# Phi's second half issued ahead of group 1's xT, squares and loads of x moved, and VectorE adding the second output bias

## The chip, the cores and the metric

The kernel runs on one core of one Trainium2 chip. Its time is the time of one execution on the device, in microseconds (us). The kernel before took 241.14 us (median of three runs, 240.82 to 241.6). All times at which something happens are microseconds from the start of the profiled span.

## The reference

`x` is (2, 2048, 512) in float32, with two batches. Each batch has a context of 77 keys and a mask of the keys. The block is a cross-attention and a feed-forward part, each with a layer norm ahead of it and a residual around it:

```python
Q, K, V = layernorm(x) @ Wq + bq, ctx @ Wk + bk, ctx @ Wv + bv
scores  = where(mask, Q @ K.T / sqrt(512), -1e9)       # the kernel folds Wq into the keys
x2      = x + softmax(scores) @ V @ Wo + bo
h       = layernorm(x2)
real    = h @ cos(theta + theta_noise)                 # 512 x 512
imag    = h @ sin(phi + phi_noise)                     # 512 x 512
out     = x2 + sqrt(real * real + imag * imag)
```

## The kernel before

The 4096 rows are eight groups of 512, each of four tiles of 128 rows; even groups belong to the first batch and odd groups to the second. The program is written out by hand: each engine has its own order of work, and semaphores tie the orders together. SP's order holds nearly all DMA issues, so a DMA goes out only when everything ahead of it on SP has gone out.

*Before the groups.* TensorE multiplies the keys (`kT`), folds Wq into them (`a_keys`), makes the values (`vT`) and multiplies these by Wo: `project_values(b, k)` adds up `vw` for batch b, in `prep[0]` for the first batch and in `pT_bank` for the second. The output bias is added there, since the probabilities of a row add up to 1: VectorE adds `bo_rows` for the first batch (L1283), while TensorE adds it for the second by a matmul of a row of ones with one row of the bias (L638), after which ScalarE copies the bank to `vw[:, 1, :]` (L981). ScalarE then squares `vw` (L984); two matmuls (L779, L780) add the energies of `a_keys` and `vw` over partitions; VectorE reads them (`vw_norm`, L1301, and `a_norm`, L1305), GpSimd makes scales of them, and ScalarE and VectorE write `vw` as two float16 parts (`vw_stack`, `vw_lo`, L1314) that three DMAs stack.

The feed-forward weights are made at the same time. theta and phi come in halves (`load_theta`, `load_phi`); phi's noise is added by a DMA that GpSimd issues once the half is there (`add_noise`, L408). Each half goes through `turns_of` (ScalarE), `reduce_angle` (VectorE, L1106), `sine` (ScalarE), `high_half_of_sine` (ScalarE) and `low_half_of_sine` (VectorE, L1113), which gives the float16 pair `w_hi`, `w_lo`.

*A group.* The scores of a group go through a softmax (`logits_of`, `top_of`, `exps`, `high_probs`, `low_probs`), a DMA transposes the probabilities (`pT`), TensorE attends (`attend_first` in group 0, `attend` later, L576 and L578), VectorE adds the residual (`residual`, L1192) and takes the statistics. GpSimd makes the reciprocal deviation with a power; in group 0 VectorE normalises (`normal_first`), later ScalarE does (`high_half`, L909). The rows `h` are split into two float16 parts (L903 or L913 on ScalarE, `low_half` L1223 on VectorE), a DMA transposes them (`transpose_h`, `hT`), and `feed` or `feed_first` gives the real and the imaginary product, each of twelve matmuls of 128x512 a tile (L600, L601, L602). In group 0 `feed_first(j, part, half)` gives one half of a product; each tile has one bank, so the real part is squared by `square_first(j, 0)` before the imaginary part goes into it. `square_first` and `square` run on ScalarE, `add_squares_first` and `add_squares` on VectorE, then `roots` on ScalarE and `finish` on VectorE, and SP stores the group. `keep_busy(n)` (L563) is n matmuls on zeros that nobody reads.

*Later groups of x.* From group 3 on the scores come from a float16 split of x, scaled by `bound_of_x` (GpSimd, after `stats_of_x` and `mean_of_x` on VectorE) and transposed by DMA (`transpose_x`); `factor_of_x` gives the factor back. `step(n)` of each engine holds group n's products beside the attention of group n + 1 and the scores of group n + 2. x(6) and x(7) go into the buffers of x(0) and x(1): SP's `step` loads x(n + 5) in steps 1 and 2.

The changed places are the order of loads on SP, SP's `step`, TensorE's list from `project_values(1, 1)` to `feed_first(0, 0, 1)`, and the lists of ScalarE and VectorE for group 0.

Of the kernel before, what the change touches and what calls it, by code (L numbers as in the profile page):

```python
# [38 lines left out]
ALU = mybir.AluOpType  # L39
# [6 lines left out]
CH = DIM // P  # L46
TILES = 4
# [24 lines left out]
def build(nc, x, xT, ctxT, mask, Wk, WqT, Wv, Wo, bq, bk, bv, bo, theta, theta_noise, phi, phi_noise, out):  # L72
    with ExitStack() as ctx:
# [187 lines left out]
        def _(sp):  # L261
            def load_x(m):
                sp.dma_start(x_of[m][:, :, :], x[m % 2, m // 2]).then_inc(x_loaded[m], 16)
# [9 lines left out]
            def load_phi(half):  # L273
                cols_ = slice(HALF * half, HALF * half + HALF)
                sp.dma_start(angle_w[1][:, cols_], phi[:, cols_]).then_inc(ld_phi[half], 16)
# [20 lines left out]
            load_theta(2)  # L296
            load_theta(3)
            load_phi(0)
            sp.wait_ge(scores_mm, 1)
            load_xT(1, 0)  # L300
            load_phi(1)

            def transpose_h(m, tiles):

# [20 lines left out]
            def step(n):  # L325

                if n < LAST:
                    if n > 1:
                        sp.wait_ge(att_mm, TILES * (n + 1))
                    transpose_probs(n + 1)  # L330
                if n == 1:
                    sp.wait_ge(scores_mm, 3)
                    transpose_x(3, [0, 1, 2, 3])
                else:
                    transpose_h(n, [2])
                    if n + 2 < GROUPS:
                        transpose_x(n + 2, [2, 3])
                transpose_h(n, [3])
                if n in (1, 2):
                    sp.wait_ge(x2_made, TILES * n)  # L340
                    load_x(n + 5)
                sp.wait_ge(result_made, n)
                sp.dma_start(out[(n - 1) % 2, (n - 1) // 2], result[:, :, :]).then_inc(stored, 16)
                if n < LAST:
                    transpose_h(n + 1, [0])
                if n + 3 < GROUPS:
                    sp.wait_ge(scores_mm, n + 3)
                    transpose_x(n + 3, [0])
                if n < LAST:
                    transpose_h(n + 1, [1])  # L350
                if n + 3 < GROUPS:
                    transpose_x(n + 3, [1])
# [161 lines left out]
        def _(pe):  # L514
# [46 lines left out]
            def keep_busy(n):  # L561
                for _ in range(n):
                    nc.tensor.matmul(re_bank[1][:, :], warm[:, 0:P], warm[:, :], start=True, stop=True)  # L563
# [66 lines left out]
            def project_values(b, k):  # L630

                bank_ = pT_bank if b else prep[0]
                pe.wait_ge(vT_ready, k + 1)
                last = nc.tensor.matmul(bank_[0:KEYS, :], vT[:, k, KEYS * b:KEYS * b + KEYS], wo[:, k, :],
                                        start=(k == 0), stop=(k == CH - 1 and b == 0))
                if k == CH - 1:
                    if b == 1:
                        last = nc.tensor.matmul(bank_[0:KEYS, :], ones[0:1, 0:KEYS], bo_rows[0:1, :],  # L638
                                                start=False, stop=True)
                    last.then_inc(vw_mm, 1)  # L640

            def score(m, batch, i):
# [127 lines left out]
            project_values(1, 1)  # L770
            attend_first(2)
            project_values(1, 2)
            pe.wait_ge(ld_bo, 16)
            project_values(1, 3)
            scores(1, 1)
            keep_busy(3)
            pe.wait_ge(key_norm_made, 1)
            pe.wait_ge(a_energy_made, 1)
            nc.tensor.matmul(pT_bank[:, 1:2], ones[:, :], a_energy[:, :], start=True, stop=True).then_inc(a_norm_mm, 1)  # L779
            nc.tensor.matmul(pT_bank[:, 0:1], ones[0:KEYS, :], key_norm[:, :], start=True, stop=True).then_inc(vw_norm_mm, 1)  # L780
            attend_first(3)
            feed_first(0, 0, 0)
            keep_busy(2)
            feed_first(0, 0, 1)
            feed_first(1, 0, 0)
            feed_first(1, 0, 1)
# [34 lines left out]
        def _(act):  # L821
# [155 lines left out]
            high_first(0)  # L977
            high_half_of_sine(0, 1)
            turns_of(1, 0)
            act.wait_ge(vw_mm, 2)  # L980
            nc.scalar.activation(vw[:, 1, :], pT_bank[0:KEYS, :], ACT.Copy).then_inc(vw_ready, 1)  # L981
            high_first(1)
            act.wait_ge(vw_ready, 2)
            nc.scalar.activation(vw_squares[:, :, :], vw[:, :, :], ACT.Square, accum_out=key_norm[:, :]).then_inc(key_norm_made, 1)  # L984
# [1 line left out]
            turns_of(1, 1)  # L986
            sine(1, 0)
            high_half_of_sine(1, 0)
            act.wait_ge(vw_scale_made, 1)
            nc.scalar.activation(vw_stack[0][0:KEYS, :, :], vw[:, :, :], ACT.Copy,  # L990
                                 scale=vw_scale[0:KEYS, 0:1]).then_inc(vw_hi_ready, 1)
            sine(1, 1)
            square_first(0, 0)
            high_half_of_sine(1, 1)
            exps(1)
            high_probs(1)
# [7 lines left out]
            square_first(3, 0)  # L1004
            high_half(1, 1)
            square_first(1, 1)
            high_half(1, 2)
            square_first(2, 1)

            def step(n):  # L1010

# [55 lines left out]
        def _(dve):  # L1067
# [225 lines left out]
            low_half(0, 0)  # L1293
            stats_and_mean(0, 2)
            normal_first(1)
            low_half_of_sine(0, 0)
            normal_first(2)
            low_half(0, 1)
            reduce_angle(1, 0)
            dve.wait_ge(vw_norm_mm, 1)  # L1300
            nc.vector.tensor_scalar(vw_norm[:, :], pT_bank[:, 0:1], TINY, None, ALU.max).then_inc(vw_norm_read, 1)  # L1301
            low_half_of_sine(0, 1)
            low_half(0, 2)
            dve.wait_ge(a_norm_mm, 1)
            nc.vector.tensor_scalar(a_norm[:, :], pT_bank[:, 1:2].to_broadcast([P, TILES]), TINY, None,  # L1305
# [14 lines left out]
            softmax_total(1)  # L1320
            normal_first(3)
            low_half(0, 3)
            stats_of_x(2, [0])
            stats_of_x(2, [1])
            dve.wait_ge(a_hi_made, 1)
# [18 lines left out]
            top_of(2)  # L1344
            stats_of_x(3, [2])
            residual(1, 3)
            add_squares_first(0)
            low_half(1, 2)
            add_squares_first(1)
            stats_of_x(3, [3])  # L1350
# [165 lines left out]
```

## Time and profile before

| | before |
| --- | --- |
| median of three runs | 241.14 us |
| lowest and highest | 240.82, 241.6 us |
| the profiled execution | 240.95 us |
| its span, first to last instruction | 239.1 us |
| instructions | 4118 |
| TensorE, VectorE, ScalarE, GpSimd busy | 96%, 77%, 66%, 35% |
| HBM read and written | 20.42 MB, 8.39 MB |

In the profile PE is TensorE's matmuls, PEld its loads of the stationary operand, DVE VectorE, ACT ScalarE, POOL GpSimd, and SP the engine that issues most DMAs; SPq is SP issuing one. L600 is line 600 of the kernel. A row such as `h_split<-h` names what is written and what is read. Matmuls are pipelined: the recorded duration of one is longer than the distance to the next, so starts are the better measure. The duration of a DMA is the time from its issue to its landing.

### The profile page before, as it was taken

How to read it: one execution, taken by the hardware profiler on the slowest of the kernel's cores; microseconds unless marked ns; L12 is line 12 of the kernel's file. 1: busy time of each engine (PE TensorE's matmuls, PEld its weight loads, DVE VectorE, ACT ScalarE, POOL GpSimd, SP SyncE). 2: the span in 40 equal slices, each digit the busy share in tenths (PEclk: the TensorE clock that was granted, in tenths of full speed). 3: DMA queues.
4: the chain of work that ended last, by engine and by line, in shares of the span. 5: the costliest groups of instructions: out<-in, count | busy, mean ns of one | idle time of the engine just before them, and what ended most of it. 6: DMA issues, size and time to landing. Idle time of an engine off the chain costs nothing.

```text
span 239.1 us, 4118 instructions
## 1 busy us (share of the span) xinstructions
PE 230.0 (96%) x1342; PEld 123.1 (51%) x1342; DVE 183.3 (77%) x363; ACT 158.1 (66%) x275; POOL 84.7 (35%) x188
## 2 busy tenths in 40 slices
PE   6999899999999998999999999999999999999992
PEld 2899437448634453455445544554455444444472
DVE  1776899996899989799978997799739672946543
ACT  2322777973367876995699469946991699166633
POOL 1002066720446385407532652264306140614000
PEclk9999999999999999999999999999999999999999
DMA  6999989999667897899579448835693344323532
GB/s 188 392 418 391 384 279 181 121 355 215 251 123 227 170 314 156 155 143 364 112 138 171 173 90 140 168 153 111 133 175 132 88 90 88 153 66 75 170 154 88
DMA packets 69935, 44.82 MB, mean 187 GB/s; under 512 B 63670, under 2 KB 63926, under 8 KB 67485
## 3 DMA queue, kind: packets, MB, share of 16 engines
q1 hardware_dynamic: 68965, 43.37, 67.0%
q0 software_dynamic: 288, 1.05, 2.6%
q10 hardware_dynamic: 664, 0.18, 0.4%
q8 instruction: 8, 0.13, 0.2%
q14 instruction: 10, 0.08, 0.1%
HBM read 20.42 MB, written 8.39 MB: 120 GB/s over the span
## 4 chain that ended last, share of the span: by engine, by line
PE 45%; DVE 15%; DMA 10%; SPq 9%; POOL 7%; ACT 6%; issue 6%; POOLq 0%; DVEq 0%; ACTq 0%
PE re L600 5%; PE re L601 5%; PE re L602 5%; DMA angle_w<-in_phi 5%; PE im L601 4%; PE im L600 4%; PE im L602 4%; SPq L278 3%; PE im L676 3%; PE im L678 3%; PE im L680 3%; PE score_bank L663 3%; DMA wo<-in_x 2%; DVE h_split L1223 2%; DVE stats L1198 2%
## 5 line engine op out<-in xcount | busy, mean ns | idle before, releaser
L452 POOL TENSOR_TENSOR veps<-mv,eps 128x1 f32<-128x1 f32 x28 | 17.7, 631 | 67.5 <-DVE mv L1205 67.5
L909 ACT ACTIVATE h<-x,shift,rstd 128x512 f32<-128x512 f32 x20 | 16.2, 812 | 35.7 <-POOL shift L459 35.7
L663 PE MATMUL score_bank<-a_split,angle_w 128*128 128x77 f16 x240 | 37.8, 199 | 0.1
L600 PE MATMUL re<-w_hi,hT 128*128 128x512 f16 x96 | 36.4, 379 | 0.7 <-DMA hT<-h_split 0.7
L602 PE MATMUL re<-w_hi,hT 128*128 128x512 f16 x96 | 36.4, 379 | 0.0
L601 PE MATMUL re<-w_lo,hT 128*128 128x512 f16 x96 | 36.4, 379 | 0.0
L1223 DVE SCALAR_TENSOR_TENSOR h_split<-h,h_split 128x512 f16<-128x512 f32 x32 | 21.9, 684 | 14.4 <-ACT h_split L913 13.6
L600 PE MATMUL im<-w_hi,hT 128*128 128x512 f16 x84 | 31.8, 379 | 0.6 <-ACT sq_im L929 0.6
L602 PE MATMUL im<-w_hi,hT 128*128 128x512 f16 x84 | 31.8, 379 | 0.0
L601 PE MATMUL im<-w_lo,hT 128*128 128x512 f16 x84 | 31.8, 379 | 0.0
L663 PEld LDWEIGHTS score_bank<-a_split,angle_w 128*128 128x128 f16 x240 | 22.3, 98 | 9.3 <-issue 0.5
L1244 DVE TENSOR_TENSOR wk<-sq_re,sq_im 128x512 f32<-128x512 f32 x27 | 18.6, 689 | 4.7 <-ACT sq_im L935 3.3
L456 POOL TENSOR_TENSOR rstd<-veps,minus_half 128x1 f32<-128x1 f32 x28 | 18.5, 662 | 0.0
L913 ACT ACTIVATE h_split<-h 128x512 f16<-128x512 f32 x28 | 17.7, 631 | 0.9
L1192 DVE SCALAR_TENSOR_TENSOR x<-att,inv_total,xb 128x512 f32<-128x512 f32 x16 | 11.9, 741 | 7.4 <-PE att L578 7.4
L1198 DVE BATCH_NORM_STATS2 stats<-x 128x6 f32<-128x512 f32 x24 | 16.6, 691 | 0.5
L935 ACT ACTIVATE sq_im<-im 128x512 f32<-128x512 f32 x28 | 16.4, 584 | 0.0
L600 PEld LDWEIGHTS re<-w_hi,hT 128*128 128x128 f16 x96 | 9.4, 98 | 13.1 <-issue 1.2
L935 ACT ACTIVATE sq_re<-re 128x512 f32<-128x512 f32 x27 | 15.6, 579 | 0.0
L602 PEld LDWEIGHTS re<-w_hi,hT 128*128 128x128 f16 x96 | 9.4, 98 | 11.3
L601 PEld LDWEIGHTS re<-w_lo,hT 128*128 128x128 f16 x96 | 9.4, 98 | 11.2 <-issue 0.3
L600 PEld LDWEIGHTS im<-w_hi,hT 128*128 128x128 f16 x84 | 8.2, 98 | 10.8 <-issue 1.1
(222 smaller groups left out, 532.7 us busy)
## 6 DMA issues: line engine op xcount, KB each, us to landing
out_rows<-wv SPq DMA_DIRECT2D x7, 1024.0 KB, 3.9
xTb<-in_xT SPq DMA_DIRECT2D x3, 1024.0 KB, 9.2
xb<-in_x SPq DMA_DIRECT2D x3, 1024.0 KB, 6.2
wk<-in_Wk SPq DMA_DIRECT2D x2, 512.0 KB, 5.4
wqT<-in_WqT SPq DMA_DIRECT2D x4, 256.0 KB, 7.1
wv<-in_Wv SPq DMA_DIRECT2D x1, 1024.0 KB, 12.9
wo<-in_Wo SPq DMA_DIRECT2D x1, 1024.0 KB, 15.6
xb<-in_x SPq DMA_DIRECT2D x4, 256.0 KB, 15.9
```

Source lines behind the costliest of these rows:

```text
L452: nc.gpsimd.tensor_tensor(veps2[:, j:j + 1], mv2[:, j, 1:2], eps[:, 0:1], ALU.add).then_inc(eps2_added, 1)
L456: nc.gpsimd.tensor_tensor(rstd2[:, j:j + 1], veps2[:, j:j + 1], minus_half[:, 0:1], ALU.pow).then_inc(rstd2_made, 1)
L600: nc.tensor.matmul(bank_[:, :], hT[j][:, 0, k, :], w_hi[part][:, k, :], start=(k == 0), stop=False)
L601: nc.tensor.matmul(bank_[:, :], hT[j][:, 0, k, :], w_lo[part][:, k, :], start=False, stop=False)
L602: last = nc.tensor.matmul(bank_[:, :], hT[j][:, 1, k, :], w_hi[part][:, k, :], start=False, stop=(k == CH - 1))
L663: last = nc.tensor.matmul(score_bank[:, KEYS * tile:KEYS * tile + KEYS], xnT[:, tile, term // 2, k, :], a_split[term % 2][:, k, KEYS * bat ...
L909: nc.scalar.activation(h[j % 2][:, :], x2_of[m][:, j, :], ACT.Identity, bias=shift2[:, j:j + 1], scale=rstd2[:, j:j + 1]).then_inc(h_made, 1)
L913: nc.scalar.activation(h_split[j][:, 0, :], h[j % 2][:, :], ACT.Copy, scale=H_SCALE).then_inc(hi_made, 1)
L935: nc.scalar.activation((sq_re, sq_im)[part][j % 2][:, :], (re_bank, im_bank)[part][j % 2][:, :], ACT.Square, scale=UNSCALE).then_inc((re_s ...
L1198: nc.vector.bn_stats(stats2[:, j, :], x2_of[m][:, j, :]).then_inc(stats2_made, 1)
L1223: nc.vector.scalar_tensor_tensor(out=h_split[j][:, 1, :], in0=h[j % 2][:, :], scalar=H_SCALE, in1=h_split[j][:, 0, :], op0=ALU.mult, op1=A ...
L1244: nc.vector.tensor_tensor(power[:, j, :], sq_re[j % 2][:, :], sq_im[j % 2][:, :], ALU.add).then_inc(power_made, 1)
```

## The change

SP issues the second half of phi ahead of the wait for the first scores and of `xT(1, 0)`, and loads x(6) and x(7) one step later. TensorE no longer adds the bias of the second batch nor waits for it; the five matmuls on zeros between the scores of group 1 and `feed_first(0, 0, 1)` are gone; `attend_first(3)` and `feed_first(0, 0, 0)` stand ahead of the two norm matmuls. VectorE adds the bias while it moves `vw` of the second batch out of PSUM, behind `normal_first(1)`, and ScalarE loses its copy. VectorE makes the low half of theta's second half ahead of `reduce_angle(1, 0)`, and adds the squares of tile 0 ahead of the statistics of x(2). ScalarE squares tile 0's real part ahead of the stacked values and tile 2's imaginary part ahead of `high_half(1, 2)`.

```diff
@@ SP @@
             load_phi(0)
+            load_phi(1)
             sp.wait_ge(scores_mm, 1)
             load_xT(1, 0)
-            load_phi(1)
...
-                if n in (1, 2):
-                    sp.wait_ge(x2_made, TILES * n)
-                    load_x(n + 5)
+                if n in (2, 3):
+                    sp.wait_ge(x2_made, TILES * (n - 1))
+                    load_x(n + 4)
@@ TensorE @@
                 last = nc.tensor.matmul(bank_[0:KEYS, :], vT[:, k, KEYS * b:KEYS * b + KEYS], wo[:, k, :],
-                                        start=(k == 0), stop=(k == CH - 1 and b == 0))
+                                        start=(k == 0), stop=(k == CH - 1))
                 if k == CH - 1:
-                    if b == 1:
-                        last = nc.tensor.matmul(bank_[0:KEYS, :], ones[0:1, 0:KEYS], bo_rows[0:1, :],
-                                                start=False, stop=True)
                     last.then_inc(vw_mm, 1)
...
             project_values(1, 2)
-            pe.wait_ge(ld_bo, 16)
             project_values(1, 3)
             scores(1, 1)
-            keep_busy(3)
+            attend_first(3)
+            feed_first(0, 0, 0)
             pe.wait_ge(key_norm_made, 1)
             pe.wait_ge(a_energy_made, 1)
             nc.tensor.matmul(pT_bank[:, 1:2], ones[:, :], a_energy[:, :], start=True, stop=True).then_inc(a_norm_mm, 1)
             nc.tensor.matmul(pT_bank[:, 0:1], ones[0:KEYS, :], key_norm[:, :], start=True, stop=True).then_inc(vw_norm_mm, 1)
-            attend_first(3)
-            feed_first(0, 0, 0)
-            keep_busy(2)
             feed_first(0, 0, 1)
@@ ScalarE @@
             turns_of(1, 0)
-            act.wait_ge(vw_mm, 2)
-            nc.scalar.activation(vw[:, 1, :], pT_bank[0:KEYS, :], ACT.Copy).then_inc(vw_ready, 1)
             high_first(1)
...
             high_half_of_sine(1, 0)
+            square_first(0, 0)
             act.wait_ge(vw_scale_made, 1)
             nc.scalar.activation(vw_stack[0][0:KEYS, :, :], vw[:, :, :], ACT.Copy,
                                  scale=vw_scale[0:KEYS, 0:1]).then_inc(vw_hi_ready, 1)
             sine(1, 1)
-            square_first(0, 0)
             high_half_of_sine(1, 1)
...
             square_first(1, 1)
+            square_first(2, 1)
             high_half(1, 2)
-            square_first(2, 1)
@@ VectorE @@
             normal_first(1)
+            dve.wait_ge(vw_mm, 2)
+            nc.vector.tensor_tensor(vw[:, 1, :], pT_bank[0:KEYS, :], bo_rows[:, :], ALU.add).then_inc(vw_ready, 1)
             low_half_of_sine(0, 0)
             normal_first(2)
             low_half(0, 1)
+            low_half_of_sine(0, 1)
             reduce_angle(1, 0)
             dve.wait_ge(vw_norm_mm, 1)
             nc.vector.tensor_scalar(vw_norm[:, :], pT_bank[:, 0:1], TINY, None, ALU.max).then_inc(vw_norm_read, 1)
-            low_half_of_sine(0, 1)
             low_half(0, 2)
...
             low_half(0, 3)
+            add_squares_first(0)
             stats_of_x(2, [0])
...
             residual(1, 3)
-            add_squares_first(0)
             low_half(1, 2)
             add_squares_first(1)
```

## Rows read from the trace of the kernel before

**Rows 1.** The page: busy time of each engine, and the granted clock by slice.

```profile
PE 230.0 (96%) x1342; PEld 123.1 (51%) x1342; DVE 183.3 (77%) x363; ACT 158.1 (66%) x275; POOL 84.7 (35%) x188
...
PEclk9999999999999999999999999999999999999999
```

**Rows 2.** TensorE's timeline: start us, us, instruction, and the idle time before it.

```profile
36.30 1.08 PE L638 MATMUL pT_bank<-bo_rows,ones 1*77 1x512 f32 x2
37.30 3.80 PE L556 MATMUL score_bank<-a_keys,xTb 128*128 128x77 f32 x32
40.94 0.81 PE L563 MATMUL re<-warm 128*128 128x512 f16 x3
41.58 0.31 PE L779 MATMUL pT_bank<-a_energy,ones 128*128 128x1 f32 x2
...
41.98 1.10 PE L569 MATMUL att<-vw,probsT 77*128 77x512 f32 x2
42.92 0.38 PE L600 MATMUL re<-w_hi,hT 128*128 128x512 f16 x1
...
44.22 0.59 PE L563 MATMUL re<-warm 128*128 128x512 f16 x2
...
72.04 0.38 PE L600 MATMUL im<-w_hi,hT 128*128 128x512 f16 x1 [0.61 <-ACT sq_im L929]
...
94.70 0.39 PE L600 MATMUL re<-w_hi,hT 128*128 128x512 f16 x1 [0.67 <-DMA hT<-h_split]
```

**Rows 3.** The chain that ended last: start us, us, what.

```profile
56.50 5.17 DMA wo<-in_x
...
73.51 0.56 POOL veps L421
...
90.85 3.72 DMA hT<-h_split
```

**Rows 4.** TensorE's timeline of weight loads.

```profile
42.56 0.10 PEld L600 LDWEIGHTS re<-w_hi,hT 128*128 128x128 f16 x1 [0.30 <-DMA hT<-h_split]
...
57.64 0.10 PEld L576 LDWEIGHTS att<-vw_stack,pT 128*128 128x128 f16 x1
```

**Rows 5.** DMA issues at 37.71, 44.6 and 52.90: count, us to landing.

```profile
hT<-h_split SPq DMA_TRANSPOSE x1, 4.8
...
hT<-h_split SPq DMA_TRANSPOSE x1, 3.1
...
pT<-p_split SPq DMA_TRANSPOSE x1, 4.7
```

**Rows 6.** VectorE's timeline.

```profile
29.21 0.69 DVE L1283 TENSOR_TENSOR vw<-re,bo_rows 77x512 f32<-77x512 f32 x1
...
38.78 1.22 DVE L1113 SCALAR_TENSOR_TENSOR w_lo<-angle_n,w_hi 128x1024 f16<-128x1024 f32 x1
40.45 0.55 DVE L1218 TENSOR_SCALAR h<-x,mv,rstd 128x512 f32<-128x512 f32 x1 [0.44 <-POOL rstd L447]
...
42.71 1.22 DVE L1113 SCALAR_TENSOR_TENSOR w_lo<-angle_n,w_hi 128x1024 f16<-128x1024 f32 x1
...
56.44 1.29 DVE L1122 BATCH_NORM_STATS2 stats<-wqT 128x6 f32<-128x512 f32 x2 [1.32 <-DMA wqT<-in_x]
...
70.52 0.69 DVE L1237 TENSOR_TENSOR wk<-wk,sq_im 128x512 f32<-128x512 f32 x1
```

**Rows 7.** ScalarE's timeline.

```profile
42.83 1.05 ACT L872 ACTIVATE angle_n<-angle_w 128x1024 f32<-128x1024 f32 x1
...
69.00 0.81 ACT L909 ACTIVATE h<-x,shift,rstd 128x512 f32<-128x512 f32 x1 [1.21 <-POOL shift L459]
```

**Rows 8.** DMA queues from 40 to 41 us: packets, MB, share of 16 engines.

```profile
q0 software_dynamic: 52, 0.18, 91.4%
q1 hardware_dynamic: 77, 0.02, 9.3%
```

**Rows 9.** The first matmuls of the run: duration ns min/median/max, first and last start us.

```profile
L519 PE MATMUL att<-warm x11: 379/608/634, 1.2 to 4.7; 128*128 128x512 f16 x11
```

## The prediction

> **What bounds the kernel now.** I read the engine table and the 40 slices first, then TensorE's timeline, the chain of work that ended last, the timelines of the other engines between 35 and 95 us, and last the DMA issues. In the table TensorE is busy for 230.0 of 239.1 us [rows 1], so the end moves only where TensorE waits or works less. After 30 us its timeline marks two waits: 0.61 us before L600 at 72.04 (feed(1, 0, 1), for a square of ScalarE) and 0.67 us before L600 at 94.70 (feed(2, 0, 0), for a transposed hT) [rows 2]. From 94.70 to the end of the bulk TensorE stands still for nothing, so what the change is worth is how far it moves the matmul at 94.70.
>
> That matmul is released by a chain, not by TensorE. From 35 us on the chain runs through VectorE and GpSimd, to low_half(0, 3) and its transpose at 55.21, the load of x(3) at 56.50 behind that on SP's queue, stats_of_x(3), bound_of_x(3) at 73.51, finish(0) at 85.05 and the transpose of h(2, 0) at 90.85 [rows 3]. TensorE itself reaches feed(2, 0, 0) at 94.70 - 0.67 = 94.03, so it trails the chain by very little: both have to become shorter before the end comes nearer.
>
> A second thing to see: TensorE's stream from 40.9 us is filled with matmuls on zeros (L563) that stand where it would wait. The weight load of feed_first(0, 0, 0) waits at 42.56 for hT(0, 0), and L576 of attend(1, 1, 0) loads at 57.64, when its pT has just landed (issued 52.90, 4.7 us) [rows 4, 5]. Work taken out ahead of such a point only makes the wait longer.
>
> **The change part by part.** *TensorE, 36 to 46 us.* Removed: the bias matmul, 37.30 - 36.30 = 1.00 us, three warm matmuls, 41.58 - 40.94 = 0.64, and two more, 44.65 - 44.22 = 0.43: 2.07 us [rows 2]. The scores then start at 36.30 and end at 39.94, attend_first(3) takes 42.92 - 41.98 = 0.94 and ends at 40.88. hT(0, 0) is still issued at 37.71 and took 4.8 us [rows 5], so feed_first(0, 0, 0) starts at 42.9 as before, after some 1.7 us of idleness. It lasts 44.22 - 42.92 = 1.30; the two norm matmuls, now behind it, take 41.98 - 41.58 = 0.40, and feed_first(0, 0, 1) starts at 44.62 in place of 44.65. Of the 2.07 us 0.03 is left. Its w_lo is there: low_half_of_sine(0, 1) ends near 42.8.
>
> *VectorE.* It gets the addition of the bias, which reads PSUM and a row tile as L1283 does: 29.82 - 29.21 = 0.61 us from start to start, 0.69 by its record; between 0.5 and 0.7 I take 0.61. It stands ahead of low_half_of_sine(0, 0), and in front of normal_first(2) there is a hole of 40.45 - (38.78 + 1.13) = 0.54 us [rows 6], so 0.07 us is left. Next, low_half_of_sine(0, 1), 43.84 - 42.71 = 1.13 us, moves ahead of reduce_angle(1, 0), which starts at 41.51 + 0.07 + 1.13 = 42.71. ScalarE's sine(1, 0) needs that: it started at 42.83 and now starts at 43.96, 1.13 us later [rows 6, 7]. Behind it stand, without a hole, high_half_of_sine(1, 0), the stacked values, sine(1, 1), square_first(0, 0) and high_half_of_sine(1, 1) (47.34); their sum is the same in the new order. The copy of vw that ScalarE loses (39.33, 0.57 us) lies ahead of this wait and gives nothing back.
>
> The added wait: vw_norm on VectorE read its norm at 42.64. The norm matmuls now end after 44.62, so VectorE, which is there at 42.71 + 1.13 = 43.84, stands until about 44.75: 0.9 us, with low_half(0, 2), reduce_angle(1, 1) and all else of VectorE behind it. Were hT(0, 0) to land after the 3.1 us of the transpose at 44.6 [rows 5], nothing would be waited for; were it later than 4.8, the wait grows by the same. I take 0.9, by the row of this very transfer. VectorE and ScalarE are then both about 1.0 us late at low_half_of_sine(1, 1) (48.78); the delays lie beside each other and do not add. (With no wait at vw_norm ScalarE alone holds it 0.75 us back.)
>
> How the transposes share the engines is a row: between 40 and 41 us the software queue (phi's noise) sent 52 packets at 91.4% and the transposes 77 small ones at 9.3% [rows 8]. "DMA: Bandwidth & Descriptors" of the Trainium skill, section "Queues, rings and completion order", says that each engine goes round the queues packet by packet, which would give small packets this little beside large ones; the trace agrees. By that rule noise that is issued about 1.1 us earlier drains earlier, hT(0, 0) lands some 0.5 us sooner as an estimate, and the sum below would be 240.9.
>
> *From 50 to 62 us.* vw_lo, its two DMAs and the transpose of the probabilities shift by 0.95: pT is issued at 53.85 and lands at 58.55, and TensorE, which arrives at 57.64, stands 0.9 us at attend(1, 1, 0). low_half(0, 3) shifts by 1.0, and with it the transpose at 55.21 and the load of x(3) at 56.50, whose 5.17 us ended VectorE's wait at 61.69: that becomes 62.7. add_squares_first(0), now ahead of the statistics of x(2), lies in VectorE's idle 1.32 us before 56.44 [rows 6]. Uncovered it would cost 0.6 there, but the wait for x(3) takes up to 1.0.
>
> *From 62 to 95 us.* VectorE works nearly without a hole from 61.69 to the mean of x(3), and add_squares_first(0) at 70.52 stood in it: 71.12 - 70.52 = 0.60 us less [rows 6]. bound_of_x(3) is 1.0 - 0.6 = 0.4 late, and so are shift, roots(0), finish(0) and the issue at 90.85. square_first(2, 1) goes ahead of high_half(1, 2), into ScalarE's idle 1.21 us before 69.00 [rows 7], and no longer waits for that addition at 71.30: TensorE's 0.61 us at 72.04 goes. TensorE reaches feed(2, 0, 0) at 94.03 + 0.9 - 0.61 = 94.3.
>
> *Loads.* x(6) goes from 84.09 to about 107, x(7) from 106.39 to about 130 (a step of 23.9 us). x(6) is wanted about 127.8 (the statistics of x(5) at 103.88 and one step), so 15 us stay after a landing of 5.8. Without it the store at 87.37 (6.3 us, against 4.4 at 110.56) is out of the way, and the transpose of 90.85 falls from 3.72 us towards the 3.1 of an unhindered one [rows 3, 5]; 0.2 of that I leave to the store: -0.4. phi's second half ahead of xT(1, 0): they landed 14.1 and 13.3 us after issue, together by 35.9; xT comes last now, at about 35.9 for scores at 36.30. If it is late, the 1.7 us of idleness behind it cover it. The noise is issued up to 1.1 us earlier; its reader, turns_of(1, 1), leads to sine(1, 0), which waits for VectorE.
>
> *Sum.* Transpose of h(2, 0): +0.4 - 0.4 = 0.0, at 94.57; TensorE at 94.3; so feed(2, 0, 0) stays at 94.7. The profiled execution took 240.95 us (span 239.1 and 1.85 around it), 0.19 under the median 241.14: forecast 241.1. With 0 to 1.3 for the wait at vw_norm and 3.1 to 3.7 for the transpose its own range is 240.6 to 241.8.
>
> **Rivals.** *The delay is swallowed by the loads* (faster). x(3) lands where it did, since its 5.17 us were spent in crowded queues and pT's 4.7 could be 3.1 [rows 5]. Then the chain loses 0.6 + 0.4 = 1.0 and TensorE 0.61: feed(2, 0, 0) at 93.7, the end at 240.1. Against it: SP issues the load only after the late low_half(0, 3).
>
> *TensorE's savings arrive in full* (faster): 2.07 + 0.61 + 0.67 = 3.35, 237.8. Against it stand the landings at 42.56 and 57.64 [rows 4].
>
> *The whole second lateness stays* (slower). The additions moved out at 70.52 give nothing, because ScalarE's h(1, 2), 1.0 late, ends VectorE's next step, and finish(0) is 1.0 late: 94.57 + 1.0 or a little more, 242.1. It decides once VectorE is over 1.7 us late at x(3), or ends that stretch by a wait. For it: low_half(1, 2) waits on ScalarE's half. Against it: that half was ready at 70.47, 0.65 before 71.12.
>
> *The clock falls in the new gap* (slower). The granted clock is at its full level, 2.4 GHz, in all slices, and 1.13 us of idleness at 5.1 us did not change that; but the first matmuls of the run, after an idle start, took 608 ns in place of 379 [rows 1, 9]. At that price the six of feed_first(0, 0, 0) cost 6 x 0.23 = 1.4 more, the norms come 1.4 later, and as VectorE's lateness goes through to the end: 242.5. "TensorE: Matmul & The Clock Gate" of the Trainium skill, section "HAM oscillation — how this bites in real kernels", speaks against taking the filling matmuls out: gaps between groups of matmuls can put the clock back to half. This trace shows no such fall.
>
> **Numbers.** Forecast 0.49; loads swallow it 0.27; savings in full 0.05; lateness stays 0.13; clock 0.06. A measurement here tells about 0.3%, 0.72 us, from no change. Faster: most of 0.27, 0.05 and a little of the forecast's low side: 0.33. Slower: 0.13 + 0.06 + 0.01 = 0.20. Same: 0.47. The range reaches from 239.7, below the first rival, to 242.5.
>
> **What would show it.** Right: TensorE idle before feed_first(0, 0, 0) at 42 to 43 us and before attend(1, 1, 0); sine(1, 0) near 44.0; VectorE waiting for the norm; no wait for the square near 72; feed(2, 0, 0) at 94.3 to 95.2, released by hT, with a transpose near 3.3 us. Wrong: hT(0, 0) landing before 41.5, statistics of x(3) not later than 61.7, matmuls longer than 379 ns after the gap, or a new TensorE wait after 95 us.

## The result, and the profile after

The changed kernel takes 241.9 us (median of 20 runs, 241.2 to 242.8); the kernel before, timed beside it on the same chip, 240.96 us. The ratio is 1.0048, 95% interval 1.0034 to 1.0061: slower by half a per cent, where no change was forecast at 241.1 us. The profiled execution took 241.83 us, 240.0 of it the span, against 240.95 and 239.1 before: +0.9 us. The readings below follow these 0.9 us through this one pair of executions.

The page of the changed kernel does not show where: TensorE loses the bias matmul and keeps its busy share, and the granted clock stands at the full level in every slice, as in [rows 1].

```profile
PE 229.8 (96%) x1335; PEld 122.5 (51%) x1335; DVE 183.7 (77%) x364; ACT 157.7 (66%) x274; POOL 83.4 (35%) x188
...
PEclk9999999999999999999999999999999999999999
```

The first reading is VectorE's timeline of the changed kernel (start us, us, instruction, idle time before it and its releaser). It answers [rows 6].

```profile
38.89 0.68 DVE L1289 TENSOR_TENSOR vw<-pT_bank,bo_rows 77x512 f32<-77x512 f32 x1
39.49 1.21 DVE L1105 SCALAR_TENSOR_TENSOR w_lo<-angle_n,w_hi 128x1024 f16<-128x1024 f32 x1
41.15 0.55 DVE L1210 TENSOR_SCALAR h<-x,mv,rstd 128x512 f32<-128x512 f32 x1 [0.45 <-POOL rstd L447]
...
43.34 1.22 DVE L1098 SCALAR_TENSOR_TENSOR angle_w<-angle_w,turns 128x1024 f32<-128x1024 f32 x1
44.48 0.15 DVE L1296 TENSOR_SCALAR vw_norm<-pT_bank 128x1 f32<-128x1 f32 x1
...
63.73 0.69 DVE L1114 BATCH_NORM_STATS2 stats<-wo 128x6 f32<-128x512 f32 x1 [1.05 <-DMA wo<-in_x]
...
74.33 0.38 DVE L1128 BATCH_NORM_AGGREGATE mv<-stats 128x2 f32<-128x6 f32 x4
```

See the hole in front of normal_first(2) (L1210). It was 0.44 us by the record in [rows 6] and is 0.45 us now, with 0.6 us of new work ahead of it. The addition (L1289) did not fill the hole; it pushed low_half_of_sine(0, 0), the hole and all behind it back. normal_first(2) starts at 41.15 in place of 40.45. This execution is 0.12 late at normal_first(0) already (35.11 for 34.99), so 0.58 us is the addition's.

The reason stands in GpSimd's timeline. It computes the power (L447) that normal_first(2) waits for, first in the kernel before, then in the changed one:

```profile
38.99 1.42 POOL L447 TENSOR_TENSOR rstd<-veps,minus_half 128x1 f32<-128x1 f32 x1
```

```profile
36.83 0.57 POOL L447 TENSOR_TENSOR rstd<-veps,minus_half 128x1 f32<-128x1 f32 x1
39.10 2.01 POOL L447 TENSOR_TENSOR rstd<-veps,minus_half 128x1 f32<-128x1 f32 x1
```

The same instruction on 128 numbers took 0.57 us just before, and then 1.42 and 2.01. It ends at 40.41 before and at 41.11 after, each time 0.41 us behind the end of VectorE's low_half_of_sine(0, 0) (38.78 + 1.22 = 40.00, 39.49 + 1.21 = 40.70). This reads as GpSimd being held until VectorE's long instruction is over, so that the hole begins where that instruction ends; two experiments below take the instruction away from the power.

From there ScalarE is late as well: sine(1, 0) starts at 44.60 (42.83 in [rows 7]) and the split probabilities at 53.12, which were at 51.21. The chain of waits of the changed kernel has the power in it, and the load of x(3) that the delay ends in; it answers [rows 3]:

```profile
39.10 2.02 POOL rstd L447
...
58.14 5.58 DMA wo<-in_x
```

That load was issued at 56.50 and took 5.17 us [rows 3]; now it is 1.64 later and takes 0.41 more. Statistics of x(3) come 2.04 later (63.73 for 61.69), the mean of x(3) 1.28 later (74.33 for 73.05) and the transpose of h(2, 0) 1.27 later (issued at 92.12).

TensorE's timeline of the changed kernel, answering [rows 2]:

```profile
41.99 0.39 PE L600 MATMUL re<-w_hi,hT 128*128 128x512 f16 x1 [0.86 <-DMA hT<-h_split]
...
45.82 0.39 PE L600 MATMUL re<-w_hi,hT 128*128 128x512 f16 x1 [0.71 <-DMA hT<-h_split]
...
51.61 0.39 PE L600 MATMUL re<-w_hi,hT 128*128 128x512 f16 x1 [0.43 <-DVE w_lo L1105]
...
70.44 0.38 PE L600 MATMUL re<-w_hi,hT 128*128 128x512 f16 x1 [0.93 <-DMA hT<-h_split]
...
81.98 0.20 PE L660 MATMUL score_bank<-a_split,angle_w 128*128 128x77 f16 x1 [0.37 <-DMA angle_w<-angle_n]
...
95.31 0.39 PE L600 MATMUL re<-w_hi,hT 128*128 128x512 f16 x1
```

The waits at 72.04 and 94.70 are gone, and five others have come. feed(2, 0, 0) starts at 95.31 in place of 94.70. At 92.12 the same matmul of an attend is 1.28 later than before; 0.67 of that is taken up by the wait that stood at 94.70, and 0.61 stays to 211 us, with nothing in between.

The last part lies after 211 us, in work that the change does not touch. VectorE's timeline, first of the kernel before, then of the changed one: statistics of a tile of x2, then the addition of two squares.

```profile
211.53 0.69 DVE L1198 BATCH_NORM_STATS2 stats<-x 128x6 f32<-128x512 f32 x1
214.36 0.69 DVE L1244 TENSOR_TENSOR wk<-sq_re,sq_im 128x512 f32<-128x512 f32 x1 [2.14 <-ACT sq_im L935]
```

```profile
212.13 0.69 DVE L1190 BATCH_NORM_STATS2 stats<-x 128x6 f32<-128x512 f32 x1
215.31 0.69 DVE L1236 TENSOR_TENSOR wk<-sq_re,sq_im 128x512 f32<-128x512 f32 x1 [2.49 <-ACT sq_re L929]
```

The statistics are 0.60 late, as TensorE is. The addition starts 2.83 us after them before and 3.18 us after them now. Of these 0.35 us 0.29 reach the end: VectorE's last addition is 0.90 late (237.24 for 236.34), that is 0.61 + 0.29.

Single executions lie apart by as much. In the fourteen traces read here normal_first(0) starts between 34.82 and 35.73 us; and in a kernel further below that has only one VectorE instruction more, at 1 us, it starts 0.36 us later than in the kernel before, but feed(2, 0, 0) 0.39 earlier. So the medians carry the loss; how its tenths are shared out up to 95 us rests on one pair of executions.

### The profile page after: what moved, and what is told of

It is laid out like the page before. It is cut to its first block, busy times and chain, and to the rows that moved or that the text cites. A ratio compares the mean times of both kernels' runs of the same rounds, so it can differ in the third digit from the quotient of the medians.

```text
span 240.0 us, 4103 instructions
## 1 busy us (share of the span) xinstructions
PE 229.8 (96%) x1335; PEld 122.5 (51%) x1335; DVE 183.7 (77%) x364; ACT 157.7 (66%) x274; POOL 83.4 (35%) x188
## 3 DMA queue, kind: packets, MB, share of 16 engines
q0 software_dynamic: 288, 1.05, 2.5%
## 4 chain that ended last, share of the span: by engine, by line
PE 50%; DMA 12%; DVE 12%; ACT 9%; POOL 8%; SPq 4%; issue 3%; POOLq 0%; ACTq 0%; DVEq 0%
DMA angle_n<-in_theta_noise 7%; PE re L600 5%; PE re L601 5%; PE re L602 5%; PE im L600 4%; PE im L601 4%; PE im L602 4%; PE score_bank L660 4%; PE im L675 3%; PE im L673 3%; PE im L677 3%; DMA wo<-in_x 2%; PE re L677 2%; PE re L675 2%; PE re L673 2%
## 5 line engine op out<-in xcount | busy, mean ns | idle before, releaser
L600 PE MATMUL im<-w_hi,hT 128*128 128x512 f16 x84 | 31.8, 379 | 0.0
L602 PE MATMUL im<-w_hi,hT 128*128 128x512 f16 x84 | 31.8, 379 | 0.0
L456 POOL TENSOR_TENSOR rstd<-veps,minus_half 128x1 f32<-128x1 f32 x28 | 18.0, 644 | 0.0
L677 PE MATMUL im<-w_hi,hT 128*128 128x512 f16 x36 | 13.7, 380 | 0.0
```

The source lines that it names most:

```text
L456: nc.gpsimd.tensor_tensor(rstd2[:, j:j + 1], veps2[:, j:j + 1], minus_half[:, 0:1], ALU.pow).then_inc(rstd2_made, 1)
L600: nc.tensor.matmul(bank_[:, :], hT[j][:, 0, k, :], w_hi[part][:, k, :], start=(k == 0), stop=False)
L602: last = nc.tensor.matmul(bank_[:, :], hT[j][:, 1, k, :], w_hi[part][:, k, :], start=False, stop=(k == CH - 1))
L677: last = nc.tensor.matmul(bank_[:, :], hT[j][:, 1, k, :], w_hi[part][:, k, :], start=False, stop=(k == CH - 1))
```

## Experiments

The change was taken apart into the squares' moves, the loads, phi's order, the bias addition and the new order round the norms. Phi's order alone was not run. What the traces show of it is the transpose of h(0, 0): it landed after 4.1 to 4.5 us in the five kernels with phi's new order, and after 4.4 to 6.5 in the nine without, in eight of these after 4.8 or more. The kernel before was timed beside each set; ratios are to it.

**The squares' moves alone.**

```
 VectorE   low_half(0, 3)
+          add_squares_first(0)
...
           residual(1, 3)
-          add_squares_first(0)
 ScalarE   square_first(1, 1)
+          square_first(2, 1)
           high_half(1, 2)
-          square_first(2, 1)
```

> The kernel before with only the squares moved: add_squares_first(0) ahead of the statistics of x(2), square_first(2, 1) ahead of high_half(1, 2). Theory A (the delay of the whole change is made by VectorE and ScalarE before 50 us, this part only gives back): TensorE's wait of 0.61 us near 72 goes, the mean of x(3) comes 0.6 earlier (72.4 to 72.6), feed(2, 0, 0) starts 0.5 to 0.7 earlier, time 240.3 to 240.6. Theory B (these moves themselves hold the statistics of x(2) up, or give nothing): feed(2, 0, 0) at 94.7 or later, time 241.0 or more.

240.09 us, ratio 0.9964 (0.9944 to 0.9984). TensorE's timeline:

```profile
93.44 0.39 PE L600 MATMUL re<-w_hi,hT 128*128 128x512 f16 x1
```

feed(2, 0, 0) is 1.26 earlier than in [rows 2], without a wait. The mean of x(3) is 0.60 earlier (72.45), as the prediction had it; 0.17 of both is the earlier start of this execution (34.82 for 34.99 at normal_first(0)). And the transpose of h(2, 0) lands after 3.1 us, not 3.72 [rows 3], although the load of x(6) still stands ahead of it (83.48). The gain is a little more than expected. This part is the only gain found in the change, and the kernel with it alone beats both others.

**The loads of x(6) and x(7) alone**, each one step later (issued at 106.25 for 84.09 and at 129.85 for 106.39).

```
-                if n in (1, 2):
-                    sp.wait_ge(x2_made, TILES * n)
-                    load_x(n + 5)
+                if n in (2, 3):
+                    sp.wait_ge(x2_made, TILES * (n - 1))
+                    load_x(n + 4)
```

> The kernel before with only x(6) and x(7) loaded one step later. Theory A (these loads cost nothing and free the transpose of h(2, 0)): that transpose takes 3.1 to 3.4 us in place of 3.72, feed(2, 0, 0) starts 0.2 to 0.5 earlier, time 240.5 to 240.9. Theory B (the later loads collide with the transposes and stores of steps 2 and 3): a new wait of TensorE between 106 and 140 us, time 241.3 or more.

240.83 us, ratio 1.0002 (0.9982 to 1.0022). h(2, 0) is transposed in 3.0 us and feed(2, 0, 0) starts at 93.92 without a wait in the profiled execution, yet the median does not move. Over all fourteen traces the transpose does go with the load: it took 3.0 or 3.1 us in the six kernels that load x(6) later, and TensorE waited for it in none; it took 3.0 to 3.7 us in the eight that load x(6) at the old place, and TensorE waited 0.24 to 0.74 us for it in five. So theory A's step is borne out and its gain is not; the interval leaves room for 0.4 us.

**The bias addition on VectorE alone.**

```
 VectorE   normal_first(1)
+          dve.wait_ge(vw_mm, 2)
+          nc.vector.tensor_tensor(vw[:, 1, :], pT_bank[0:KEYS, :], bo_rows[:, :], ALU.add).then_inc(vw_ready, 1)
           low_half_of_sine(0, 0)
...
 ScalarE
-          act.wait_ge(vw_mm, 2)
-          nc.scalar.activation(vw[:, 1, :], pT_bank[0:KEYS, :], ACT.Copy).then_inc(vw_ready, 1)
...
 TensorE
-                        last = nc.tensor.matmul(bank_[0:KEYS, :], ones[0:1, 0:KEYS], bo_rows[0:1, :],
-                                                start=False, stop=True)
...
-            pe.wait_ge(ld_bo, 16)
```

> The kernel before with only the second bias moved from TensorE and ScalarE to VectorE, behind normal_first(1). Theory A (GpSimd's power for tile 2 cannot end while low_half_of_sine(0, 0) runs on VectorE, so the idle time ahead of normal_first(2) moves with it and does not take the addition in): normal_first(2) starts 0.6 later (about 41.05), idle time ahead of it again about 0.45, feed(2, 0, 0) 0.4 to 0.7 later, time 241.4 to 241.7. Theory B (the idle time takes the addition in): normal_first(2) at 40.5, time as before within 0.2.

241.54 us, ratio 1.0044 (1.0020 to 1.0068). GpSimd's and VectorE's timelines:

```profile
39.08 2.01 POOL L447 TENSOR_TENSOR rstd<-veps,minus_half 128x1 f32<-128x1 f32 x1
```

```profile
41.13 0.55 DVE L1212 TENSOR_SCALAR h<-x,mv,rstd 128x512 f32<-128x512 f32 x1 [0.44 <-POOL rstd L447]
```

The rows of the changed kernel come back with this edit alone: power held for 2.01 us, hole of 0.44 still there. That the addition lies in a hole is refuted. In this execution feed(2, 0, 0) is 0.38 late and the last addition 0.63, 0.10 of it the start.

**The order round the norms alone**: five fillers out, attend_first(3) and feed_first(0, 0, 0) ahead of the norm matmuls.

```
 TensorE
-          keep_busy(3)
+          attend_first(3)
+          feed_first(0, 0, 0)
...
-          attend_first(3)
-          feed_first(0, 0, 0)
-          keep_busy(2)
 VectorE
+          low_half_of_sine(0, 1)
           reduce_angle(1, 0)
...
-          low_half_of_sine(0, 1)
```

(square_first(0, 0) ahead of the stacked values goes with it.)

> The kernel before with only the order around the norms changed: no matmuls on zeros, attend_first(3) and feed_first(0, 0, 0) ahead of the norm matmuls, low_half_of_sine(0, 1) ahead of reduce_angle(1, 0), square_first(0, 0) ahead of the stacked values. Theory A (reduce_angle(1, 0) 1.13 later makes all of ScalarE to the probabilities of group 1 that much later): sine(1, 0) near 44.0, pT issued and low_half(0, 3) about 1.0 later, x(3) about 1 us later, feed(2, 0, 0) 0.9 to 1.2 later, time 241.8 to 242.2. Theory B (TensorE's idle time lets its clock fall): matmuls longer than 379 ns after 42 us. Theory C (the harm is the addition, not this): time as before within 0.3.

241.57 us, ratio 1.0052 (1.0025 to 1.0079). Power 1.42 us here; but VectorE waits for the norm, as the prediction had it for the whole change:

```profile
44.99 0.16 DVE L1300 TENSOR_SCALAR vw_norm<-pT_bank 128x1 f32<-128x1 f32 x1 [0.67 <-PE pT_bank L781]
```

x(3) comes 1.46 late (63.15), and feed(2, 0, 0) starts at 95.31; 0.46 of both is the later start of this execution (35.45 for 34.99 at normal_first(0)). So the time is less than theory A's, and its own part of feed(2, 0, 0), 0.15 us, is far less than the 0.9 to 1.2 named: what makes up the ratio this one execution does not show.

In the whole change the wait for the norm is gone (no idle time before L1296 above). The addition is not the reason, as the wait is gone too in the changed kernel without it, which follows next:

```profile
44.25 0.16 DVE L1300 TENSOR_SCALAR vw_norm<-pT_bank 128x1 f32<-128x1 f32 x1
```

There hT(0, 0) landed 4.3 us after its issue, here 4.9, and up to 50 us the two kernels differ by phi's order alone: with it TensorE is done with the norm earlier. The ratios of the parts add up to -0.36 + 0.02 + 0.44 + 0.52 = 0.62%, without phi's order; the whole is 0.48%, the same within the intervals.

**The whole without the bias addition**, and **the whole without the new order**: each the changed kernel with the part above taken out.

> The changed kernel with the second bias back on TensorE and the copy back on ScalarE; all other edits kept. Theory A (addition 0.6 us and new order about 1 us, one behind the other, less 0.6 from the squares): normal_first(2) at 40.5 to 40.9 with GpSimd's power back at 1.4 us, VectorE waits 0.4 to 0.9 for the norm, ScalarE's sine(1, 0) near 44.0; time 241.2 to 241.6, under the changed kernel's 241.9 by less than the 0.6 that the addition cost, since the wait for the norm takes its place. Theory B (the new order alone makes the whole loss): time as the changed kernel.

> The whole change without the new order round the norms: fillers, attend_first(3), feed_first(0, 0, 0), square_first(0, 0) and low_half_of_sine(0, 1) stand as in the kernel before; squares, loads, phi and the bias addition as in the changed kernel. Theory A (the parts add up; the squares' moves give back 0.36%, the bias addition costs 0.44%): ratio 1.000 to 1.003, sine(1, 0) near 43.5, the mean of x(3) at 72.9 to 73.2, feed(2, 0, 0) at 94.0 to 94.5. Rival (phi's earlier half or the bias addition is the whole loss, and the order round the norms nothing): ratio near 1.005, as the whole change.

241.13 us, ratio 1.0026 (1.0008 to 1.0044), and 241.53 us, ratio 1.0014 (0.9985 to 1.0043). By the ratios the addition is worth 0.22% inside the change and the order 0.34%, within about 0.2 and 0.3. The addition is not the whole loss, since 0.26% stays without it. Whether the order is the whole loss the second kernel does not tell, as its interval takes in 1; against that stands the addition alone, which cost 0.44%. In the first kernel VectorE waited only 0.1 us for the norm where 0.4 to 0.9 were expected. For the second the ratio is theory A's. Its steps are only half so: sine(1, 0) started at 43.55, as expected, but then ScalarE waited 0.95 us for GpSimd ahead of the stacked values (of that more below), the mean of x(3) came at 73.86 and feed(2, 0, 0) started at 94.83, 0.3 to 0.9 later than named.

**The addition behind low_half_of_sine(0, 0)**, that is in the hole itself: the bias kernel with the addition and its wait moved.

```
           normal_first(1)
-          dve.wait_ge(vw_mm, 2)
-          nc.vector.tensor_tensor(vw[:, 1, :], pT_bank[0:KEYS, :], bo_rows[:, :], ALU.add).then_inc(vw_ready, 1)
           low_half_of_sine(0, 0)
+          dve.wait_ge(vw_mm, 2)
+          nc.vector.tensor_tensor(vw[:, 1, :], pT_bank[0:KEYS, :], bo_rows[:, :], ALU.add).then_inc(vw_ready, 1)
           normal_first(2)
```

> The kernel before with only the second bias moved to VectorE, but placed behind low_half_of_sine(0, 0), that is between it and normal_first(2). Theory A (GpSimd's power is held by low_half_of_sine(0, 0) and by nothing else): the addition lies in the idle time of 0.45, normal_first(2) starts at 40.5 to 40.7 in place of 41.13 with the addition ahead, time within 0.3 of the kernel before (240.7). Theory B (any addition there costs its 0.6, because VectorE's list is full or because the addition holds GpSimd too): normal_first(2) at 41.0 or later, time 241.3 or more.

242.05 us, ratio 1.0078 (1.0047 to 1.0109): worse, not better. VectorE did what was expected, but the sums that ScalarE makes for the key norm wait for the addition, and TensorE waits for these. VectorE, ScalarE and TensorE by their timelines, then the windows of 42 to 46 us (busy times; PEclk is the granted clock, 0.74 and 0.50):

```profile
39.75 0.68 DVE L1292 TENSOR_TENSOR vw<-pT_bank,bo_rows 77x512 f32<-77x512 f32 x1
40.35 0.53 DVE L1212 TENSOR_SCALAR h<-x,mv,rstd 128x512 f32<-128x512 f32 x1
```

```profile
40.46 1.06 ACT L978 ACTIVATE vw_squares<-vw 77x1024 f32<-77x1024 f32 x1 [0.63 <-DVE vw L1292]
```

```profile
41.66 0.38 PE L775 MATMUL pT_bank<-a_energy,ones 128*128 128x1 f32 x2 [1.08 <-ACT vw_squares L978]
```

```profile
core 0: us, PE busy (x) PEld busy (x) DVE busy (x) ACT busy (x) POOL busy (x), PEclk, DMA share, GB/s
42.00:44.00 2.00, 2.00 (x7) 0.81 (x7) 2.00 (x4) 2.00 (x3) 1.23 (x1) 0.74 1.18 78
44.00:46.00 2.00, 2.00 (x6) 0.76 (x5) 2.00 (x4) 1.33 (x3) 1.91 (x4) 0.50 0.46 96
```

The hole is filled: normal_first(2) starts at 40.35, with no idle time before it. But TensorE stood still for 1.08 us, its clock was at the lower level, 1.2 GHz, from 43 to past 46 us, and attend(1, 1, 0) came 1.8 us late (59.57 for 57.74). In eight of this kernel's ten timed executions the mean granted clock was 0.993 or less. The theory was right on VectorE and wrong on the time: it had left out who reads the sum.

**GpSimd's power freed from VectorE**: normal_first(2) ahead of low_half_of_sine(0, 0), in the changed kernel, and in the kernel before with the squares' moves.

```
-          low_half_of_sine(0, 0)
           normal_first(2)
+          low_half_of_sine(0, 0)
```

> The changed kernel with normal_first(2) ahead of low_half_of_sine(0, 0). Theory A (the power is held by low_half_of_sine): GpSimd's power for tile 2 takes about 0.6 us in place of 2.0, normal_first(2) starts near 39.8, reduce_angle(1, 0) about 0.3 earlier than in the changed kernel, time 241.5 to 241.8. Theory B (the power is long for a reason of GpSimd's own): 1.4 us or more also here, and VectorE idle ahead of normal_first(2) for over 1 us.

> The kernel before with the squares' moves alone (addition of squares 0 and the square of tile 1 of group 2 earlier) and normal_first(2) ahead of low_half_of_sine(0, 0) on VectorE, so that GpSimd's power for it no longer runs beside the 1.13 us of VectorE's low half. Theory A: GpSimd's power of 1.42 us falls to about 0.55, the hole of 0.44 us on VectorE goes, all later work of VectorE is 0.3 to 0.4 earlier than with the squares' moves alone, and the time is 239.7 to 239.9 (240.09 with the squares' moves alone; ratio 0.994 to 0.996). Rival (the hole only moves to the next wait, for ScalarE or for a transposed h): 240.1 as with the squares' moves alone, ratio 0.9964.

241.82 us, ratio 1.0043 (1.0021 to 1.0065), and 241.45 us, ratio 1.0017 (0.9998 to 1.0037). The power is free in both, 0.54 and 0.55 us, and nothing is won by the times (in the profiled execution of the first feed(2, 0, 0) starts at 94.74, 0.57 earlier than in the changed kernel, the last addition 0.26 earlier). In the second kernel VectorE now waits for it openly, 0.71 us, and GpSimd is held at the next place, where it makes the factor that ScalarE scales the stacked values with. GpSimd and ScalarE:

```profile
39.73 0.55 POOL L447 TENSOR_TENSOR rstd<-veps,minus_half 128x1 f32<-128x1 f32 x1
...
43.88 2.06 POOL L480 TENSOR_TENSOR vw_norm_inv<-vw_norm,minus_half 128x1 f32<-128x1 f32 x1 [3.60 <-DVE vw_norm L1301]
```

```profile
46.87 1.15 ACT L990 ACTIVATE vw_stack<-vw,vw_scale 77x1024 f16<-77x1024 f32 x1 [0.88 <-POOL vw_scale L482]
```

That power (L480) took 0.92 us in the changed kernel, 1.45 in the kernel before, and 2.06 here and in the kernel without the new order: it ends 0.4 us behind the end of one or the other of VectorE's two-tile instructions beside it. Here it let 0.88 us of waiting into ScalarE's stream. The expectation of 239.8 was wrong: the rival that the hole moves to the next wait held, and took the squares' gain with it.

**Fillers put back**: keep_busy(5) ahead of feed_first(0, 0, 0) in the changed kernel.

> The changed kernel with five matmuls on zeros ahead of feed_first(0, 0, 0), in the gap that the removed ones left. Theory A (nothing hangs on the gap): same starts of feed_first(0, 0, 0) and of the norm matmuls, time as the changed kernel, 241.7 to 242.1. Theory B (the idle gap lets the clock of TensorE fall or delays the start): matmuls shorter than in the changed kernel after 42 us, time 241.2 or less.

242.08 us, ratio 1.0061 (1.0036 to 1.0085): no gain. The granted clock is full from 40 to 50 us with and without the fillers; the rival that the gaps cost clock in the changed kernel falls.

**The addition of squares at 215 us.** In the first of two kernels the kernel before gets one VectorE instruction more at 1 us (the counts that others wait for are raised with it); in the second the bias kernel gets one ScalarE instruction more at 4.5 us.

```
-          nc.vector.memset(bq_cols[:, :, :], SM_SCALE)
+          nc.vector.memset(bq_cols[:, 0:2, :], SM_SCALE)
+          nc.vector.memset(bq_cols[:, 2:CH, :], SM_SCALE)
```

```
           nc.scalar.activation(act_scratch[:, 0:1], zero[:, :], ACT.Exp)
+          nc.scalar.activation(act_scratch[:, 2:3], zero[:, :], ACT.Exp)
```

> The kernel before with VectorE's first memset of bq_cols cut into two halves: one VectorE instruction more, at 1 us, where VectorE waits until 6.3 us anyway; nothing else is changed. It bears on the last 25 us: in the five kernels that have the bias addition on VectorE the addition of squares near 215 us starts 3.18 us after the statistics of x2 before it, in the other five 2.83 us. Theory A (the place of VectorE's instructions in its own stream decides): here too 3.2 us, and the end 0.35 us later. Rival (it comes from ScalarE's or TensorE's missing instruction, or from the addition itself): 2.83 us as in the kernel before, the span within 0.2 us of 239.1.

> The bias addition on VectorE alone, and one more ScalarE instruction near 4.5 us (an exponential of a zero column, 0.2 us, in a stretch where ScalarE waits until 9.2 us), so that ScalarE's stream has as many instructions as in the kernel before. Theory B (ScalarE's missing copy shifts the order in which the squares near 214 us are seen): the addition of squares near 215 us starts 2.83 us after the statistics before it. Rival (VectorE's extra instruction): 3.18 us as with the bias addition alone. The rest as with the bias addition alone: GpSimd's power of 2.0 us at 39.1, span about 239.8 or, by theory B, 239.4.

VectorE's timeline of the first:

```profile
211.14 0.69 DVE L1199 BATCH_NORM_STATS2 stats<-x 128x6 f32<-128x512 f32 x1
214.32 0.69 DVE L1245 TENSOR_TENSOR wk<-sq_re,sq_im 128x512 f32<-128x512 f32 x1 [2.49 <-ACT sq_re L935]
```

The addition starts 3.18 us after the statistics, with nothing but one instruction more on VectorE, 213 us earlier. In the second kernel it is 3.19 us: ScalarE's count is not it. What counts is VectorE's own stream: all eight kernels that have one more instruction on it ahead of this addition show 3.2 us, all six others 2.8. ScalarE is not late: the addition starts 0.20 us after the end of the last square that it reads (sq_im) in the six, and 0.55 after it in the eight, then 0.07 behind ScalarE's next square. What VectorE does in the 0.35 us no row shows. The first took 240.76 us in its one timed run, so what the shift costs by itself is read from the profiles (0.2 us there: feed(2, 0, 0) 0.39 earlier, the last addition 0.19 earlier), not from times.

The second took 243.02 us in its one run. TensorE waited 1.62 us for hT(0, 0), and its clock fell as it had in the hole kernel:

```profile
44.42 0.61 PE L600 MATMUL re<-w_hi,hT 128*128 128x512 f16 x1 [1.62 <-DMA hT<-h_split]
```

A matmul of 0.61 us in place of 0.38: the transpose landed 6.5 us after its issue, in the bias kernel itself after 4.4, and up to there the two differ by one early ScalarE instruction alone. A landing can differ by that much; whether by chance one run each does not tell.

## Why the prediction was wrong, and where it was right

**The step that failed** is the one on VectorE: the hole of 0.54 us in front of normal_first(2) was to take in the addition, "so 0.07 us is left". It cost 0.58. The hole was taken for free time; it is the tail of GpSimd's power, which ends 0.4 us behind low_half_of_sine(0, 0), and the addition stood ahead of that. The rows for this were there: the releaser in [rows 6] is POOL L447, and the question to ask of it was when it began and what it had beside it. That the cost is the hole's is shown by the bias addition alone, which brings back the same rows and 0.44%, the delay at 215 us below included.

The 0.51 us do not go through the rest of the prediction's sum undiminished: VectorE would have waited that much less at vw_norm, and only ScalarE carries them on, 0.75 + 0.51 = 1.26 us where 1.0 was taken. x(3) was 2.04 late. Of the 1.04 more than said, 0.26 are this, 0.12 the later start of this execution and 0.41 the load's own longer time; about 0.25 stay open.

**A second step that failed** is TensorE's own path, which was to reach feed(2, 0, 0) at 94.3. It reached it at 95.31 without a wait for hT: 94.03 + 0.66 at attend(1, 1, 0) - 0.61 at 72.04, as the prediction had them or nearly, but then + 0.93 at 70.44 and + 0.37 at 81.98, which were not in the sum. Together that is 95.4.

**What was missing** is the 0.35 us at 215 us, of which 0.29 reach the end: the end was to move as far as feed(2, 0, 0) does. It moved by 0.61 + 0.29 = 0.90; the medians differ by 0.94. That they agree so well with one pair of executions is in part luck.

"SBUF — State Buffer" of the Trainium skill, section "Who interferes with whom", says that a VectorE instruction with two inputs in SBUF contends with a GpSimd instruction that reads SBUF, over ports that only one of them can hold, and that one with at most one such input, outside the modes that use two ports, leaves GpSimd alone. The rows agree with both halves: low_half_of_sine (two tiles, both in SBUF) holds the power until 0.40 or 0.41 us past its end in all twelve kernels in which it stands ahead of normal_first(2), and beside the bias addition (one input in PSUM) the power took 0.54, in the changed kernel with the power freed.

Point by point:

- TensorE's 2.07 us are eaten by the wait for hT(0, 0): right. It waits 0.86 and 0.71, and attend(1, 1, 0) is 0.66 later, not earlier. hT(0, 0) was there after 4.2 us (37.83 to 41.99), not 4.8: the estimate that the prediction made by the rule of the Trainium skill ("DMA: Bandwidth & Descriptors", section "Queues, rings and completion order") had its size, but the 240.9 that stood with it did not follow, as the chain ran elsewhere. By the prediction's own row, too, 42.9 was late: hT(0, 0) releases the weight load at 42.56, and only attend_first(3), which the change moves away, kept the matmul until 42.92.
- sine(1, 0) late by low_half_of_sine(0, 1): the mechanism right, 1.77 late where 1.13 was said; the rest is the hole and the start.
- A wait of 0.9 at vw_norm: none in the whole change, 0.67 with the order alone, as hT(0, 0) landed earlier in the whole. ScalarE carried the delay instead, 1.9 us at the split probabilities where 1.0 was said; pT was issued at 54.47 for 53.85, x(3) read at 63.73 for 62.7.
- 0.60 less at 70.52: right, 2.04 late becomes 1.28. The wait at 72.04 goes: right; that 0.43 at 51.61, 0.93 at 70.44 and 0.37 at 81.98 come was not seen.
- The transpose of h(2, 0) at 3.3 us for 3.72: right in direction, it landed after 3.1, as in all six kernels with the later load. But the loads alone moved the median by 0.02%: with the load in place 3.72 was among the longest of eight landings, and three of them were 3.0 to 3.2.
- The loads cost nothing: right.
- The clock does not fall in the change: right, at gaps of 0.86 and 0.71 us. What that rival feared does occur: the clock fell behind gaps of 1.08 and 1.62 us in two experiments, though not behind 1.05 and 1.48 in the changed kernel with the power freed. "TensorE: Matmul & The Clock Gate", section "HAM oscillation — how this bites in real kernels", of the Trainium skill tells of a kernel whose clock fell again at each wait between groups of matmuls. The waits there are longer than these; here it fell behind two waits and stayed full behind two others.
- The rival on the slower side, 242.1, came near the measured time, and its condition was met: it decides once VectorE is over 1.7 us late at x(3), and VectorE was 2.04 late. Its reason did not hold, as the additions moved out did give time, so its number is met by luck.

## What to carry to other kernels

An idle stretch on an engine is room only if what ends it does not hang on the instruction that you push back: find the releaser's own start and duration, and see whether its time is its work or its being held. When VectorE and GpSimd both read SBUF, place VectorE's long two-tile instructions where no small GpSimd result is waited for, and ask what the next such place is: here freeing one power won nothing. Where a kernel stands within half a per cent of its best, run the parts of a change one at a time: here one part alone was worth 0.36% and two others cost 0.44 and 0.52%.

## What was not expected of the hardware

A GpSimd power on 128 numbers takes 0.54 to 0.57 us, and 0.92 to 2.06 us beside VectorE's two-tile instructions, in steps set by the ends of these. One more instruction on VectorE, at 1 us or at 39 us, makes one addition near 215 us start 0.35 us late, in every kernel that has it. And TensorE's clock went to its lower level behind a single gap of 1.08 us, for more than 3 us, while it stayed at the full one behind gaps of 1.05 and 1.48 us in another kernel.
